# The experts' loop of a decoder layer: TensorE's pass rotated, its table row read mid-pass, VectorE's order changed

**Profile.** How to read it: one execution, slowest core, us unless ns; L and a number is a source line. 1 busy time by engine, 2 the same in 40 slices (tenths; PEclk the granted TensorE clock), 3 DMA queues, 4 the chain that set the end, 5 groups by cost and what they waited for, 6 DMA issues and landing times.

```text
span 1039.4 us, 17074 instructions
## 1 busy us (share of the span) xinstructions
PE 844.0 (81%) x3667; PEld 580.2 (56%) x3668; DVE 518.7 (50%) x2601; ACT 296.4 (29%) x763; POOL 534.7 (51%) x511
## 2 busy tenths in 40 slices
PE   5869898989995986877388888888889888888870
PEld 2544485547653853554266666666566665666650
DVE  1246967796679678766033333333333333333325
ACT  2222132113211210111133333333333333333333
POOL 1430273767377838537435555555545555555543
PEclk9979999998898998777699999999999999999995
DMA  9459330422032158203446678878868787668557
GB/s 241 130 159 268 121 89 13 168 76 81 20 135 89 46 202 269 102 13 124 125 79 115 136 177 187 183 168 187 180 128 189 158 173 174 128 135 173 97 97 242
DMA packets 105375, 145.05 MB, mean 140 GB/s; under 512 B 14160, under 2 KB 84793, under 8 KB 105145
## 3 DMA queue, kind: packets, MB, share of 16 engines
q1 hardware_dynamic: 73817, 98.16, 32.2%
q0 software_dynamic: 30944, 45.96, 23.9%
q10 hardware_dynamic: 576, 0.52, 0.2%
HBM read 81.84 MB, written 62.76 MB: 139 GB/s over the span
## 4 chain that ended last, share of the span: by engine, by line
PE 42%; issue 17%; DMA 15%; POOL 13%; DVE 10%; ACT 1%; SPq 1%; DVEq 0%; POOLq 0%; ACTq 0%
DMA acc<-ye,tw 13%; PE bank L876 12%; PE bank L893 8%; POOL expert_rows L1710 8%; PE bank L673 5%; PE bank L558 3%; PE bank L869 2%; PE bank L884 2%; DVE p L1255 2%; POOL acc L1757 2%; POOL p L1701 2%; PE bank L665 2%; PE bank L615 1%; PE bank L700 1%; DMA xg<-expert_rows 1%
## 5 line engine op out<-in xcount | busy, mean ns | idle before, releaser
L1757 POOL DMA_INDIRECT acc<-ye,tw x164 | 254.9, 1555 | 248.6 <-ACT ye L1136 118.6
L876 PE MATMUL bank<-wgu,xgT 128*128 x664 | 219.2, 474 | 57.5 <-issue 56.9
L876 PEld LDWEIGHTS bank<-wgu,xgT 128*128 128x128 f32 x664 | 121.4, 193 | 124.8 <-issue 73.4
L1710 POOL DMA_INDIRECT expert_rows<-stg,slot x128 | 125.7, 982 | 99.8 <-DVE slot L1372 61.5
L893 PE MATMUL bank<-wd,hT 88*128 x656 | 155.3, 379 | 0.0
L893 PEld LDWEIGHTS bank<-wd,hT 88*128 88x128 f32 x656 | 118.0, 190 | 12.9
L1129 ACT ACTIVATE sg<-bank 128x176 f32<-128x176 f32 x166 | 52.6, 317 | 246.8 <-PE bank L876 246.8
L1560 DVE COPY hT<-bank 88x256 f32<-88x256 f32 x166 | 62.5, 415 | 114.1 <-PE bank L884 114.0
L1255 DVE CUSTOM_DVE_ANT_0 p<-bank,dj 128x128 f32<-128x128 f32 x512 | 109.8, 287 | 7.3 <-PE bank L644 4.8
L1136 ACT ACTIVATE ye<-bank,tw 128x256 f32<-128x256 f32 x164 | 77.7, 474 | 67.2 <-PE bank L893 67.2
L1557 DVE TENSOR_TENSOR hh<-sg,bank 128x176 f32<-128x176 f32 x166 | 53.5, 337 | 58.7 <-ACT sg L1129 58.2
(11 more groups left out here) (232 smaller groups left out, 1113.2 us busy)
## 6 DMA issues: line engine op xcount, KB each, us to landing
xg<-expert_rows SPq DMA_DIRECT2D x170, 160.5 KB, 2.8
wgu<-in_wgu SPq DMA_DIRECT2D x48, 352.0 KB
expert_rows<-pad SPq DMA_DIRECT2D x1, 10272.0 KB, 44.8
wd<-in_wd SPq DMA_DIRECT2D x48, 176.0 KB
wgu<-in_wgu SPq DMA_DIRECT2D x1, 5632.0 KB
key_table<-kcs SPq DMA_DIRECT2D x12, 256.0 KB
wd<-in_wd SPq DMA_DIRECT2D x1, 2816.0 KB
acc<-ye,tw POOLq DMA_INDIRECT x164, 4.1
```

The costliest lines, as they stand in the source:

```text
L876: last = mm(bank[u % 2][:, 0:2 * I_R], xgT[u][:, k, :], wgu[:, place[u], k, :].rearrange("p o i -> p (o i)"), start=(k == 0), stop=(k == K ...
L1710: g.indirect_dma_start(rows, bass.IndirectOffsetOnAxis(ap=slot[:, t, i:i + 1], axis=0), stg[:, t, :], None).then_inc(disp, 16)
L1757: g.indirect_dma_start(acc[u % 2], bass.IndirectOffsetOnAxis(ap=tw[u][:, 0:1].bitcast(I32), axis=0), ye[u][:], None, compute_op=ALU.add).t ...
```

**Starting point.**

- time, median of 3 runs: 1041.43 us (1038.8 to 1043.21)
- span of the profiled execution: 1039.4 us
- TensorE matmuls busy: 844.0 us (81%)
- VectorE busy: 518.7 us (50%)
- ScalarE busy: 296.4 us (29%)
- GpSimd busy: 534.7 us (51%)
- scatter-adds in the loop: 164, four a pass
- granted TensorE clock, 600 to 1000 us: 1.00 in each stretch of 100 us
- mean busy share of the DMA engines, 600 to 900 us: 0.75 to 0.80

**Task.**

```python
def _mlp(x, gw, uw, dw):
    return jax.nn.silu(x @ gw.T) * (x @ uw.T) @ dw.T
...
x = hidden_states.reshape(B * S, H)
rw = _route(x, gate_w, gate_bias)          # tokens x 64, 8 not zero in a row
expert_out = jax.vmap(lambda gw_, uw_, dw_: _mlp(x, gw_, uw_, dw_))(Wg, Wu, Wd)
routed = jnp.einsum('eth,te->th', expert_out, rw)
shared = _mlp(x, Sg, Su, Sd)
out = (routed + shared).reshape(B, S, H)
```

**Modification.** On TensorE, `gate_up` of the second pair moves from the top of the pass to its end (and once ahead of the loop). The table row of the next pass is read between the down matmuls of the first pair and the transposes of its hidden rows, 12 registers instead of 23; the slots of the pass are kept in four registers that the next pass reads. Waits of `gate_up` and `down` are put on the first matmul of each block instead of on an instruction ahead of it, and the waits for ScalarE's results and for the weights move to the second transpose of the group before. On VectorE the pass is ordered anew: the hand-over of a pair, then the taking of the same pair's next rows, then the gated product and the copy of the other pair; its row has 8 registers instead of 16.

```diff
--- before.py
+++ after.py
@@ -861,61 +861,85 @@
             pe.wait_ge(sm["dv_acc"], B * NT + CREDIT)
             quads = quads_of(pe)
 
-
-            def transpose_rows(us, q):
+            def lowered(x):
+                return x if isinstance(x, int) else pe.lower_val(x)
+
+            def transpose_rows(us, q, evicted):
                 for u in us:
-                    pe.wait_ge(me["xg_ld"][u], q * 16 + 16)
                     for k in range(KC):
+                        if k == 0:
+                            pe.wait_ge(me["xg_ld"][u], q * 16 + 16)
+                        elif evicted:
+                            pe.wait_ge(me["ac_y"][(u + 2) % UB], q + (CREDIT + u // 2 - 1))
                         last = tr(bank[2 + u % 2][:, k * P:(k + 1) * P], xg[u][:, k * P:(k + 1) * P], ident[:])
                     last.then_inc(me["pe_xT"][u], 1)
 
             def gate_up(us, q, place):
+                ready = lowered(q + (1 + CREDIT))
                 for u in us:
-                    pe.wait_ge(me["ac_xT"][u], q + (1 + CREDIT))
                     for k in range(KC):
                         last = mm(bank[u % 2][:, 0:2 * I_R], xgT[u][:, k, :], wgu[:, place[u], k, :].rearrange("p o i -> p (o i)"),
                                   start=(k == 0), stop=(k == KC - 1))
+                        if k == 0:
+                            last._wait_ge(me["ac_xT"][u], ready)
                     last.then_inc(me["pe_gu"][u], 1)
 
-            def transpose_hidden(us, q):
+            def transpose_hidden(us, q, loaded=None):
                 for u in us:
-                    pe.wait_ge(me["dv_h"][u], q + (1 + CREDIT))
                     for i in range(2):
+                        if i == 0:
+                            pe.wait_ge(me["dv_h"][u], q + (1 + CREDIT))
+                        elif loaded is not None:
+                            pe.wait_ge(w_ld, loaded)
                         last = tr(bank[4 + u % 2][0:IH, i * P:(i + 1) * P], hh[u % 2][:, i * IH:(i + 1) * IH], ident[:])
                     last.then_inc(me["pe_th"][u], 1)
 
             def down(us, q, place):
+                ready = lowered(q + (1 + CREDIT))
                 for u in us:
-                    pe.wait_ge(me["dv_hT"][u], q + (1 + CREDIT))
-
-                    pe.wait_ge(me["ac_y"][(u + 2) % UB], q + (CREDIT + u // 2))
                     for i in range(2):
                         last = mm(bank[6 + u % 2][:, 0:C], hT[u % 2][:, i, :], wd[:, place[u], i, :].rearrange("p o c -> p (o c)"),
                                   start=(i == 0), stop=(i == 1))
+                        if i == 0:
+                            last._wait_ge(me["dv_hT"][u], ready)
                     last.then_inc(me["pe_dn"][u], 1)
 
-            def places(row):
-                return [bass.ds(value(pe, r, E - 1) & (RING - 1), 1) for r in row]
+            kept = [pe.alloc_register(f"place{u}") for u in range(UB)]
+
+            def next_row(name, q):
+                regs = [pe.alloc_register(f"{name}{i}") for i in range(QW)]
+                pe.load(regs, tabs[0:1, bass.ds(q * QW, QW)])
+                return [value(pe, r, E - 1) & (RING - 1) for r in regs[1:2 * UB:2]], value(pe, regs[2 * UB + 2], E) & (2 * E - 1)
+
+            def keep(slots):
+                for u in range(UB):
+                    pe.reg_mov(kept[u], slots[u])
+
+            def places(slots):
+                return [bass.ds(x, 1) for x in slots]
 
             pe.wait_ge(w_ld, 32 * RING)
-            place = places(step_row(pe, "first", 0, UB)[1::2])
-            transpose_rows((0, 1), 0)
+            slots, _ = next_row("first", 0)
+            place = places(slots)
+            transpose_rows((0, 1), 0, False)
             gate_up((0, 1), 0, place)
-            transpose_rows((2, 3), 0)
+            transpose_rows((2, 3), 0, False)
             transpose_hidden((0, 1), 0)
+            gate_up((2, 3), 0, place)
+            keep(slots)
             with pe.Fori(0, quads) as q:
-                row = step_row(pe, "step", q, QW + 2 * UB + 3)
-                own, after = places(row[1:2 * UB:2]), places(row[QW + 1:QW + UB:2])
-                gate_up((2, 3), q, own)
-                transpose_rows((0, 1), q + 1)
-                down((0, 1), q, own)
-                transpose_hidden((2, 3), q)
-
-                pe.wait_ge(w_ld, (value(pe, row[QW + 2 * UB + 2], E) & (2 * E - 1)) * 32)
+                now = places([pe.snap(r, min_val=0, max_val=RING - 1) for r in kept])
+                transpose_rows((0, 1), q + 1, True)
+                down((0, 1), q, now)
+                slots, limit = next_row("step", q + 1)
+                after = places(slots)
+                transpose_hidden((2, 3), q, limit * 32)
                 gate_up((0, 1), q + 1, after)
-                transpose_rows((2, 3), q + 1)
-                down((2, 3), q, own)
+                transpose_rows((2, 3), q + 1, True)
+                down((2, 3), q, now)
                 transpose_hidden((0, 1), q + 1)
+                gate_up((2, 3), q + 1, after)
+                keep(slots)
 
 
         @block.scalar
@@ -1551,27 +1575,37 @@
                     v.tensor_copy(twn[u][:, 0:1].bitcast(I32), xg[u][:, C:C + 1].bitcast(I32))
                     v.tensor_copy(twn[u][:, 1:2], xg[u][:, bass.ds(value(dve, row[2 * u + 1], E - 1) + (C + 1), 1)]).then_inc(me["dv_tk"][u], 1)
 
-            def hidden(us, q):
+            def gated_hidden(us, q):
                 for u in us:
                     dve.wait_ge(me["ac_sg"][u], q + (1 + CREDIT))
                     v.tensor_tensor(hh[u % 2][:], sg[u % 2][:], bank[u % 2][:, I_R:2 * I_R], ALU.mult).then_inc(me["dv_h"][u], 1)
+
+            def hidden_T(us, q):
                 for u in us:
                     dve.wait_ge(me["pe_th"][u], q + (1 + CREDIT))
                     v.tensor_copy(hT[u % 2][:], bank[4 + u % 2][0:IH, 0:2 * P].rearrange("p (i t) -> p i t", i=2)).then_inc(me["dv_hT"][u], 1)
+
+            def hand_over(us, q):
                 for u in us:
                     dve.wait_ge(me["dv_tk"][u], q + (1 + CREDIT))
                     dve.wait_ge(me["sc"][u], q * 16 + 16)
                     v.tensor_copy(tw[u][:], twn[u][:]).then_inc(me["dv_tw"][u], 1)
 
-            row = step_row(dve, "first", 0, UB)
+            row = step_row(dve, "first", 0, 2 * UB)
             take((0, 1), 0, row)
-            hidden((0, 1), 0)
+            gated_hidden((0, 1), 0)
+            take((2, 3), 0, row)
+            hidden_T((0, 1), 0)
             with dve.Fori(0, quads) as q:
-                row = step_row(dve, "step", q, QW + UB)
-                take((2, 3), q, row)
-                hidden((2, 3), q)
-                take((0, 1), q + 1, row[QW:])
-                hidden((0, 1), q + 1)
+                row = step_row(dve, "step", q + 1, 2 * UB)
+                hand_over((0, 1), q)
+                take((0, 1), q + 1, row)
+                gated_hidden((2, 3), q)
+                hidden_T((2, 3), q)
+                hand_over((2, 3), q)
+                take((2, 3), q + 1, row)
+                gated_hidden((0, 1), q + 1)
+                hidden_T((0, 1), q + 1)
 
 
             for i, (b, ts) in enumerate(LAST):
```

**Forecast.** The prediction took TensorE to bound the experts' loop; hiding 0.9 us of its 1.36 us hole in each of 41 passes saves 37 us, with nothing subtracted for scatter-adds. It forecast 1004 us, range 984 to 1030.

**Effect.** Faster: a run takes 2.6% less time than it did.

| | before | after |
|---|---|---|
| time, median (4 runs each, same chip) | 1042.32 us | 1016.14 us |
| ratio, 95% interval | 1 | 0.9743 (0.9703 to 0.9783) |
| span of the profiled execution | 1039.4 us | 1014.3 us |
| first to last transpose of hidden rows in the loop | 487.6 us | 456.0 us |
| median, shortest, longest pass | 11.62, 11.45, 14.43 us | 10.64, 9.94, 15.77 us |

The kernel became 2.6% faster. In the profiled executions the loop is 31.6 us shorter; the stages ahead of it, which the change doesn't touch, happen to be some 6 us longer (over all kernels of this study, the loop's first row load is issued anywhere between 510.1 and 519.8 us).

A forecast was written before the change was run, and what follows sets the result against it.

The forecast's parts named there:

- TensorE bounds the loop: Experts' loop: TensorE bounds the time, with passes of 11.61 us, matmuls running unbroken for 10.2 us, then a hole.
- the hole can be won: Top of TensorE's pass: it waits only for its own instruction stream, 1.36 us a pass, 46.3 us in 34 passes.
- the cap: TensorE's holes over 41 passes: 56 us, the most that the change can win.
- 0.9 of the 1.36 us would be hidden: TensorE's row read: about 0.9 us runs while queued matmuls still work, 0.4 to 0.5 us stays open.
- its 1.3 us: TensorE's smaller row read, behind the down projections' matmuls: about 1.3 us, estimated from VectorE's 1.57 us at its own reading.
- The eight slots: Top of TensorE's old loop: eight slots worked out from a table row of 23 registers, part of the hole.
- the scatter-adds would need 9.5 to 10 us a pass: Two scatter-adds in a row per accumulator: 8.4 us, with restarts 9.5 to 10, under a pass of 10.7 us.
- each restart: Between scatter-adds to one accumulator: restarts bring the 8.4 us of two landings to some 9.5 to 10, an estimate.
- VectorE's hand-over "now stands ahead" of the gated product: VectorE's loop: the hand-over, which waits for a landing, now stands ahead of the taking and the gated product.
- 37 us were forecast for the hole: TensorE's hole: 0.9 us of 1.36 goes in each of 41 passes, 41 x 0.9 = 37 us.

**Why the prediction was right in its time and wrong in three of its steps.**

**The main cause.** Before, TensorE stood still for 1.36 us in each of 41 passes while its instruction stream read a table row and worked out slots. The rotated loop, with the read between the down matmuls and the transposes of the hidden rows, takes that hole away: undisturbed passes last 9.95 us, not 11.6. With an accumulator for each of a pass's four blocks, so that no scatter-add waits for one of another block (the two added accumulators are left out of the sum), the change brings the kernel from 1037 to 974 us. In the real kernel, with two accumulators, it brings only 26 us, 1042 to 1016, since the pass is then set by the chain of scatter-adds, which lifts the loop from 420 to 456 us.

**That TensorE bounds the loop, and the hole can be won: right, but the cap was too low.** The hole was put at 56 us at most, 41 x 1.36; with the scatter-adds unchained the whole change was worth 63 us. The hole cost more than its length: the gate and up matmuls behind one took 2.63 us of the chain of waits, those without one 2.37, so 1.36 + 0.26 = 1.62 us a pass, 66 us in 41.

**That 0.9 of the 1.36 us would be hidden: wrong, all of it was.** The prediction thought that a read hides behind as many matmuls as are queued just ahead of it, and set its 1.3 us against part of the 1.73 us of the down projections. The traces show something else: the stream begins the read when the last semaphore wait ahead of it is over, and the matmuls behind the read begin 3.27 us after that (23 registers at the top of the loop, median of 38 passes), 2.34 us (12 registers at the top) or 1.56 us (12 registers in the rotated loop, behind the transposes). In the old place that wait is for VectorE's product, which ends about 1.9 us before the queued matmuls run out. What is over 1.9 us is the hole: 1.36 us with the large read, 0.46 with the small one at the top, and none with 1.56 us unless the product is late. In the new place the last wait is for the copy of the transposed hidden rows, which in an undisturbed pass ends 4.2 us ahead of the gate and up matmuls (809.67 to 813.91), so that even the large read leaves no hole: with four accumulators 975.5 us with it, 973.8 with the small one. This wait is put on the matmul itself, so the stream may be free even earlier; no run tells the two apart. The smaller read alone, at the top of the old loop and with four accumulators, leaves the hole of 0.46 us and is worth some 27 of the 63 us. The read was put at 1.3 us; no run measures it by itself, but the shortest stretch that holds it took 1.56. The eight slots that the prediction counts in the old row are six, and nothing in its sum rests on them.
**That the scatter-adds would need 9.5 to 10 us a pass and take back little: wrong, and it is where the rest of the gain went.** Each accumulator takes two scatter-adds a pass, one after the other. A landing takes 4.5 us from its issue at the median, 4.2 before, and between a landing and the next issue lie 0.8 to 2.1 us in the chain of waits, so two come to about 11 us (2 x 4.5 + 2 x 1.1; 11.1 us from 797.07 to 841.52, over four passes), no longer under a pass of 9.95. The prediction had taken some 0.6 to 0.8 us for each restart. VectorE then waits for landings (159 us of 330, 71 before) with the gated product behind that wait, and TensorE for the product: 25.5 us, 3.2 before. VectorE's new order isn't the reason: with VectorE's old loop beside TensorE's new one, TensorE waits 27.1 us for the product. With four accumulators the time is 974 us instead of 1016, 42 us less. In the kernel before, the same four gained 4 us: a pass of 11.6 us had room for the chain. The sign was there, as landings made up 33% of the chain of waits of the kernel before, 600 to 930 us. The Trainium skill (DMA: Bandwidth & Descriptors, Rules for kernel authors) asks to wait for an accumulating transfer's semaphore before another access of the same bytes. No run here shows what comes of leaving that out; the four accumulators kept the rule by giving each its own bytes.

**That VectorE's hand-over "now stands ahead" of the gated product: wrong as a reading of the code.** It stood ahead of it in the old order too. What the new order changes is which rows are taken behind it and where VectorE's own row is read. VectorE's new order alone, with TensorE's old loop, made the kernel slower, 1.0175 of the time (1.0108 to 1.0242); TensorE's part alone had 0.9797 (0.9731 to 0.9862) against 0.9743 (0.9703 to 0.9783) for both. So the gain is TensorE's, and what VectorE's order adds to it is too small for these intervals (in one profiled execution each, the loop took 463.6 us without it and 456.0 with it).

**The time.** 1004 us was forecast and 1016 measured, inside 984 to 1030. That it came so close is partly luck, as the two misses have opposite signs and partly cancel: 37 us were forecast for the hole, and without the chain the change was worth 63, 26 more; nothing was taken off for the chain, and it took back 37 (63 less 26).

What stays open: the share of the rotation by itself (no run has the small read mid-pass in the old loop, or the large one behind the transposes in the rotated one), the share of the waits that moved on to the matmuls, and why VectorE's new order makes its product late more often in the old loop.

**What to carry to other kernels.**

Ask of a register read in an engine's stream not what runs beside it but when the last wait ahead of it is over: the distance from there to the work that needs the registers must be longer than the read. Before counting a hole on the bounding engine as the gain, work out the period of each serial chain in the loop (here two landings and two restarts, 11 us) with its waits between steps included; it caps the gain though it cost at most 0.7% before. To see the cap, take the chain away in both kernels: it was worth 4 us in the old one and 42 in the new.

**What the runs showed of the hardware.**

- With the large read at the top of the loop, the lag from the last product to the matmuls behind the read stayed within 3.02 to 3.68 us in 73 passes of two kernels (median 3.27), while the holes ranged from 1.14 to 2.87 us: the stretch has nearly a fixed length, the hole doesn't.
- A stall of 3.69 us on TensorE in the kernel after, in which it did nothing, was followed by eight matmuls that took 4.24 us rather than 2.53, at a granted clock of 0.56 in 863 to 866 us, that is near the lower of its two levels (1.2 of 2.4 GHz); at 0.90 in the next 4 us it was nearly back. This stall cost about 1.7 us more than its length.
- Shorter stalls went either way in that kernel: behind stalls of 1.50, 1.75, 1.80 and 2.66 us the next eight gate and up matmuls took 4.01, 4.26, 3.71 and 4.90 us (granted clock 0.50 to 0.68 in the 4 to 5 us from there), behind 1.65 and 2.03 us 2.57 and 2.56 (clock 1.00). The five slow groups took 8.5 us more than usual together. In the kernel with the read behind the transposes and four accumulators, a group took 4.32 us even behind stalls of 0.20 and 1.08 us with four transposes between them.
